# Two-layer cross-attention: constants and inputs of the last stage prepared during layer 1's attention, statistics read from PSUM, normalisation on ScalarE

**Profiler page.** The page is one execution under the profiler, slowest core; times in us unless marked ns, Lnnn a source line. Parts: engine busy times, 40 slices in busy tenths (PEclk is TensorE's granted clock), DMA queues, the critical chain, the costliest instruction groups (busy, mean ns, idle before and its releaser), DMA issues. The chain is left out here.

```text
span 1840.1 us, 39004 instructions
## 1 busy us (share of the span) xinstructions
PE 1626.7 (88%) x14676; PEld 694.6 (38%) x14676; DVE 1426.3 (78%) x1690; ACT 1268.5 (69%) x1864; POOL 246.1 (13%) x596
## 2 busy tenths in 40 slices
PE   6999479899986999289999999999999999999966
PEld 5666134444432443023333333333333333333326
DVE  3777556666634665599999999999999999999928
ACT  2333157677763774068888888888888888888870
POOL 2454301111102021300000000000000000000002
PEclk9999589999997999589999999999999999999998
DMA  5998665545511341212211212212122222221101
GB/s 159 276 279 258 165 149 109 116 106 107 116 40 61 124 134 23 55 37 41 41 40 40 42 41 41 41 41 41 42 42 41 42 42 42 42 42 41 32 24 46
DMA packets 227122, 147.27 MB, mean 80 GB/s; under 512 B 160021, under 2 KB 202133, under 8 KB 226918
## 3 DMA queue, kind: packets, MB, share of 16 engines
q1 hardware_dynamic: 219622, 127.05, 28.7%
q0 software_dynamic: 7296, 17.57, 3.2%
HBM read 103.72 MB, written 36.60 MB: 76 GB/s over the span
## 5 line engine op out<-in xcount | busy, mean ns | idle before, releaser
L1228 ACT ACTIVATE a_probs<-a_psum 128x1024 f32<-128x1024 f32 (+2 forms) x1376 | 1050.6, 806 | 228.6 <-PE a_psum L1121 119.2
L1347 DVE TENSOR_REDUCE a_m_two<-a_psum 128x1 f32<-128x1024 f32 (+1 forms) x768 | 829.8, 1108 | 125.3 <-PE a_psum L1083 117.6
L1083 PE MATMUL a_psum<-a_keys,a_queries 48*128 48x512 bf16 (+2 forms) x2560 | 476.4, 339 | 93.1 <-DVE a_m_two L1347 26.3
L1133 PE MATMUL a_psum<-a_probs,a_values 128*32 128x256 f32 (+1 forms) x8192 | 557.8, 387 | 0.1
L1121 PE MATMUL a_psum<-a_queries,a_keys 50*128 50x512 bf16 (+1 forms) x1664 | 413.9, 384 | 14.2 <-ACT a_probs L1228 3.6
L1351 DVE TENSOR_REDUCE a_m_two<-a_psum 128x2 f32<-128x1024 f32 (+1 forms) x320 | 351.4, 1115 | 43.0 <-PE a_psum L1083 43.0
L1133 PEld LDWEIGHTS a_psum<-a_probs,a_values 128*32 128x32 f32 (+1 forms) x8192 | 211.2, 109 | 257.3 <-issue 168.7
L1083 PEld LDWEIGHTS a_psum<-a_keys,a_queries 48*128 48x128 bf16 (+1 forms) x2560 | 144.5, 95 | 296.3 <-DVE a_m_two L1347 94.5
L1121 PEld LDWEIGHTS a_psum<-a_queries,a_keys 50*128 50x128 bf16 (+1 forms) x1664 | 100.8, 94 | 255.1 <-ACT a_probs L1228 178.7
L1117 PE MATMUL a_psum<-a_queries,a_keys 99*128 99x256 bf16 x768 | 127.0, 281 | 35.6 <-DMA a_queries<-mrows 23.4
L905 POOL COPY a_values<-a_values_in 128x104 f32<-128x104 f32 (+1 forms) x96 | 33.3, 347 | 866.8 <-PE a_psum L1133 829.5
(11 more groups left out here) (120 smaller groups left out, 916.6 us busy)
## 6 DMA issues: line engine op xcount, KB each, us to landing
a_keys<-kp SPq DMA_DIRECT2D x768, 26.0 KB
proj_hT<-in_ctxT SPq DMA_DIRECT2D x16, 800.5 KB, 9.2
mid_mask<-in_mask SPq DMA_DIRECT2D x16, 800.5 KB, 4.3
kp<-proj_pc_k SPq DMA_DIRECT2D x32, 288.0 KB, 4.2
a_keys<-kp SPq DMA_DIRECT2D x32, 288.0 KB
v<-proj_vals POOLq DMA_DIRECT2D x8, 768.0 KB, 4.9
a_keys<-kp SPq DMA_DIRECT2D x32, 192.0 KB
a_queries<-qp SPq DMA_DIRECT2D x32, 192.0 KB
```

Source lines behind the costliest of these rows:

```text
L1083: mm = nc.tensor.matmul(max_psum[:, n % 2, i, at:at + keys_n], queries[slot][r0:r1, j, qb * P:(qb + 1) * P], keys[slot][r0:r1, j % KH, k0: ...
L1133: mm = nc.tensor.matmul(out_psum[32 * j:32 * j + 32, :], values[G % 2][0:rows, fast.FIRST // P + kb, j % KH, :], probs_ring[0:rows, 2 * kb ...
L1228: nc.scalar.activation(probs_ring[0:rows, halves[0]:halves[-1] + 1, :], buf[0:rows, 0:len(halves), :], ACT.Exp).then_inc(probs_ready, 1)
L1347: ins = dve.tensor_reduce(m_two[:, G % 2, jq, at:at + 1], buf, AX.XY, ALU.max)
```

**Timings so far.**

| | before |
|---|---|
| device time, median of 3 runs | 1848.81 us (1845.68 to 1854.12) |
| time of the profiled execution | 1841.83 us |
| span of the profile | 1840.1 us |
| mean granted TensorE clock | 0.957 |
| PE, DVE, ACT, POOL busy over the span | 88%, 78%, 69%, 13% |
| layer 1's attention, 764 to 1783 us: PE, DVE, ACT busy | 959.6, 935.0, 871.4 us |
| last stage, 1800 to 1840.1 us: PE, DVE, POOL, ACT busy | 24.9, 34.5, 12.0, 0.8 us |

**Reference program.**

```python
# layer 0: latents x (8x256x256) attend to [ctx (8x1601x256), x], 16 heads of 16
attn_out = attn_out @ out_w + out_b + residual
out = rmsnorm(attn_out, postnorm_w)
x = gelu(out @ mlp_w1 + mlp_b1) @ mlp_w2 + mlp_b2 + residual
# layer 1: x attends to ctx, 32 query heads of 8 over 8 key heads
scores = einsum('bkgld,bksd->bkgls', q, k) * scale + encoder_attention_mask
attn = softmax(scores); out = einsum('bkgls,bksd->bkgld', attn, v)
out = out.reshape(b, l, H) @ Wo + bo
x = out + hidden_state
mu = mean(x, axis=-1); var = mean((x - mu) ** 2, axis=-1)
return (x - mu) * rsqrt(var + 1e-6) * gamma + beta
```

**Modification.** The last stage's weights, bias, gamma and beta are loaded at the start of layer 1's attention. Behind its own work there, GpSimd makes the selection matrix and the identity and adds the output bias to the residual `x_T`; VectorE inverts the denominators of batches 0 to 3, loaded in the last batch's round. The last stage loads and inverts the other half. It works in groups of two tiles: VectorE reads the statistics straight from PSUM and makes a scale and a shift, and ScalarE writes the normalised tile from PSUM with them; beta is added two groups later. The wait for the middle stage's query stores moves from the end of its block to the places of layer 1's attention that need them, and the middle stage makes its selection matrix in four parts.

```diff
         def inputs_stored(eng):
 
-            if proj:
-                for i in range(2):
-                    proj.late_stored(eng, i, B // 2)
+            producer.late_stored(eng)
...
-                if following:
-                    following.load(sp, t, scratch["x_T"])
+                following.load(sp, t, scratch["x_T"])
...
+                        if not L0 and last and G == NG // 2:
+                            for i in range(2):
+                                sp.wait_ge(stored[i], 16 * STORES * (NG // 2) * (B // 2))
+                            following.load_den(sp, scratch, 0)
...
+                if not L0:
+                    following.prepare(pool, scratch["x_T"])
...
                 if not L0:
                     whole(B - 1, NG - 1)
+                    following.invert_den(dve, 0)
...
-def selection(pool, tile, sem, D):
+def selection(pool, tile, sem, D, first=0):
+
 
 
 
     heads, D_half = H // D, P // D
-    blocks = P // heads
     c = tile[:].rearrange("p (r i) n -> p r i n", i=HALVES)
+    blocks = c.shape[1]
+    start, made = D * heads * first, 3 * (first // blocks)
     pattern = [[D * heads, blocks], [D * D_half, HALVES], [1, P]]
     pool.memset(tile[:], 1.0).then_inc(sem, 1)
-    pool.wait_ge(sem, 1)
-    pool.affine_select(out=c, in_=c, compare_op=ALU.is_ge, fill=0.0, base=0, pattern=pattern, channel_multiplier=-D).then_inc(sem, 1)
-    pool.wait_ge(sem, 2)
-    pool.affine_select(out=c, in_=c, compare_op=ALU.is_ge, fill=0.0, base=D - 1,
+    pool.wait_ge(sem, made + 1)
+    pool.affine_select(out=c, in_=c, compare_op=ALU.is_ge, fill=0.0, base=start, pattern=pattern, channel_multiplier=-D).then_inc(sem, 1)
+    pool.wait_ge(sem, made + 2)
+    pool.affine_select(out=c, in_=c, compare_op=ALU.is_ge, fill=0.0, base=D - 1 - start,
                        pattern=[[-step, n] for step, n in pattern], channel_multiplier=D).then_inc(sem, 1)
...
+        self.q_stored = [sems.enter_context(nc.semaphore(f"mid_q_stored{i}")) for i in range(2)]
+        self.q_stored_pool = [sems.enter_context(nc.semaphore(f"mid_q_stored_pool{i}")) for i in range(2)]
+
+    def queries_stored(self, eng, i, chunks):
+
+        stores = G1 // 2 * CB
+        eng.wait_ge(self.q_stored[i], 16 * stores * chunks)
+        eng.wait_ge(self.q_stored_pool[i], 16 * stores * chunks)
+
+    def late_stored(self, eng):
+        for i in range(2):
+            self.queries_stored(eng, i, NCH // 2)
...
                 sp.wait_ge(flag_stored, 16)
-                for i in range(2):
-                    queries_stored(sp, i, NCH // 2)
 
...
             def _(pool):
+                selection(pool, chosen[:, 0:HALVES * CB], chosen_set, D0)
                 pool.memset(eps[:], EPS).then_inc(constants, 1)
                 pool.memset(mean_of[:], 1.0 / H).then_inc(constants, 1)
-                selection(pool, chosen, chosen_set, D0)
+                for c in range(1, NCH):
+                    selection(pool, chosen[:, HALVES * CB * c:HALVES * CB * (c + 1)], chosen_set, D0, CB * c)
...
-                        if c % 2 == 0:
-                            pe.wait_ge(chosen_set, 3)
-                            pe.wait_ge(inverted, 1)
+                        pe.wait_ge(chosen_set, 3 * (c + 1))
+                        pe.wait_ge(inverted, 1)
...
+class FinishInputs:
+
+
+    def __init__(self, nc, ctx):
+        sb = lambda name, shape: ctx.enter_context(nc.sbuf_tensor("fin_" + name, shape, F32))
+        sem = lambda name: ctx.enter_context(nc.semaphore("fin_" + name))
+        self.w_o, self.b_o = sb("w_o", [P, HALVES, H]), sb("b_o", [P, HALVES])
+        self.gamma, self.beta = sb("gamma", [P, H]), sb("beta", [P, H])
+        self.chosen, self.ident, self.den = sb("chosen", [P, B, P]), sb("ident", [P, P]), sb("den", [P, 2, SQ])
+        self.loaded, self.chosen_set, self.ident_done, self.x_biased = sem("loaded"), sem("chosen_set"), sem("ident_done"), sem("x_biased")
+        self.den_in = [sem(f"den_in{i}") for i in range(2)]
+        self.inverted = sem("inverted")
+        self.LOADS = 4
+
+    def load(self, sp, t, x_T):
+        row = lambda name: t[name].rearrange("(a n) -> a n", a=1).to_broadcast([P, H])
+        for dst, src in ((self.w_o[:], t["ow1"].rearrange("(i p) n -> p i n", p=P)), (self.b_o[:], t["ob1"]),
+                         (self.gamma[:], row("gamma")), (self.beta[:], row("beta"))):
+            sp.dma_start(dst, src).then_inc(self.loaded, 16)
+
+    def load_den(self, sp, scratch, i):
+        sp.dma_start(self.den[:, i], scratch["den1"][4 * i:4 * i + 4].rearrange("b h q -> (b h) q")).then_inc(self.den_in[i], 16)
+
+    def invert_den(self, dve, i):
+        dve.wait_ge(self.den_in[i], 16)
+        dve.reciprocal(self.den[:, i], self.den[:, i]).then_inc(self.inverted, 1)
+
+    def prepare(self, pool, x_T):
+        selection(pool, self.chosen, self.chosen_set, D1)
+        identity(pool, self.ident, self.ident_done)
+        pool.wait_ge(self.loaded, 16 * self.LOADS)
+        for i in range(HALVES):
+            for b in range(B):
+                pool.tensor_scalar(x_T[:, i, b], x_T[:, i, b], self.b_o[:, i:i + 1], None, ALU.add).then_inc(self.x_biased, 1)
+
+
+def finish(nc, t, scratch, out, inputs):
 
     with ExitStack() as ctx:
         sb = lambda name, shape, dt: ctx.enter_context(nc.sbuf_tensor("fin_" + name, shape, dt))
         sem = lambda name: ctx.enter_context(nc.semaphore("fin_" + name))
         psum = ctx.enter_context(nc.psum_tensor("fin_psum", [P, 8, 512], F32))
-        w_o = sb("w_o", [P, HALVES, H], F32)
-        b_o, gamma, beta = sb("b_o", [P, H], F32), sb("gamma", [P, H], F32), sb("beta", [P, H], F32)
-        attn_T = scratch["attn_T"]
-        den = sb("den", [P, 2, SQ], F32)
-        chosen = sb("chosen", [P, B, P], F32)
-        x_T = scratch["x_T"]
-        ident = sb("ident", [P, P], F32)
+        attn_T, x_T = scratch["attn_T"], scratch["x_T"]
+        w_o, chosen, den, ident = inputs.w_o, inputs.chosen, inputs.den, inputs.ident
         y = sb("y", [P, NT, H], F32)
         stats = sb("stats", [P, NT, 6], F32)
         mean_var = sb("mean_var", [P, NT, 2], F32)
         std = sb("std", [P, NT], F32)
-        ident_done = sem("ident_done")
-        den_in, chosen_set, den_inverted = sem("den_in"), sem("chosen_set"), sem("den_inverted")
+        shift = sb("shift", [P, NT], F32)
         spread, multiplied = sem("spread"), sem("multiplied")
-        proj_in, affine_in = sem("proj_in"), sem("affine_in")
-        proj_full, proj_read, stat_step, eps_added = sem("proj_full"), sem("proj_read"), sem("stat_step"), sem("eps_added")
-        root, inverted, normed = sem("root"), sem("inverted"), sem("normed")
-        scaled, shifted, stored = sem("scaled"), sem("shifted"), sem("stored")
+        proj_full, stat_step, eps_added, root, scaled_by, shifted_by = [sem(name) for name in
+                                                                       ("proj_full", "stat_step", "eps_added", "root", "scaled_by", "shifted_by")]
+        normed, scaled, shifted, stored = sem("normed"), sem("scaled"), sem("shifted"), sem("stored")
+        RING = 6
 
         with nc.Block() as block:
             @block.sync
             def _(sp):
-                row = lambda name: t[name].rearrange("(a n) -> a n", a=1).to_broadcast([P, H])
-
-                sp.dma_start(den[:], scratch["den1"].rearrange("(c b) h q -> (b h) c q", c=2)).then_inc(den_in, 16)
-                sp.dma_start(w_o[:], t["ow1"].rearrange("(i p) n -> p i n", p=P)).then_inc(proj_in, 16)
-                sp.dma_start(b_o[:], row("ob1")).then_inc(proj_in, 16)
-                sp.dma_start(gamma[:], row("gamma")).then_inc(affine_in, 16)
-                sp.dma_start(beta[:], row("beta")).then_inc(affine_in, 16)
+                inputs.load_den(sp, scratch, 1)
                 for b in range(B):
                     sp.wait_ge(shifted, QB * (b + 1))
                     sp.dma_start(out[b].rearrange("(a p) h -> p a h", p=P), y[:, b * QB:(b + 1) * QB]).then_inc(stored, 16)
@@ -1797,15 +1844,10 @@
 
             @block.gpsimd
             def _(pool):
-                selection(pool, chosen, chosen_set, D1)
-                identity(pool, ident, ident_done)
-
-                for c in range(NCH):
-                    for T in range(c * CT, (c + 1) * CT):
-                        if T == 0:
-                            pool.wait_ge(affine_in, 32)
-                        pool.wait_ge(normed, T + 1)
-                        pool.tensor_tensor(y[:, T], y[:, T], gamma[:], ALU.mult).then_inc(scaled, 1)
+                pool.wait_ge(inputs.loaded, 16 * inputs.LOADS)
+                for T in range(NT):
+                    pool.wait_ge(normed, T + 1)
+                    pool.tensor_tensor(y[:, T], y[:, T], inputs.gamma[:], ALU.mult).then_inc(scaled, 1)
 
             @block.tensor
             def _(pe):
@@ -1815,89 +1857,87 @@
                         n = HALVES * c + i
                         if n >= 2:
```

(157 more changed lines are left out.)

2 lines of the change are left out of this document (1 added, 1 removed).

**After the run.** The edit saved 0.86% of the run time.

The changed kernel took 1832.76 us (median of 5 runs, 1831.98 to 1833.87) where the kernel before took 1848.06 us on the same chip (5 runs, 1845.68 to 1854.12). The ratio is 0.9914, with a 95% interval of 0.9895 to 0.9932: 15.3 us less.

What follows compares the result with a forecast made beforehand. One chain was taken to set the time, with VectorE setting the last stage's end. Savings of 6.2 + 9.4 + 2.4 + 1.5 = 19.5 us gave about 1829.5 us; forecast 1830 us, between 1822 and 1840.

Steps and rivals of the forecast that it cites:

- Start of the last stage: Start of the last block: denominators' load (2.86 us) and inversion (3.36 us) no longer delay the first matmuls; 6.2 us saved.
- The tiles: Rest of the last stage: VectorE sets the end and loses bias add and normalising pass; net 9.4 us saved.
- 0.67 us a tile: Last stage: TensorE's time per tile as read from the chain, claimed to stay under VectorE's new pace of 1.5 us.
- the forecast's terms: VectorE's work in the last stage: minus 5.4 us bias add and 8.8 us normalising, plus 2.4 us small operations and 1.7 us reciprocal.
- the way through ScalarE at the end: Tail of the last stage: an added hop through ScalarE, costing about 0.7 us.
- the forecast's model: Last stage: VectorE alone sets the pace, almost without gaps, while TensorE and GpSimd stay under its 1.5 us; net 9.4 us saved.
- Start of the middle stage: First matmul waits for a quarter of the selection matrix, not all of it (ready 560.83 us; reciprocal 558.45 us): 2.4 us saved.
- The step into attention: Middle stage to layer 1's attention: the next block need not wait for query stores to land; an estimated 1.5 us saved.
- GpSimd's work moved into attention: Layer 1's attention: GpSimd's added work falls into the 30 us it idles before attention ends, and delays nobody.
- change of rhythm of 3%: Long attention: moved buffers and extra loads make 3% on its 1,019 us, giving 1860 us; chance of slower 0.03.

**Why the forecast of 1830 us was right in direction and range, and where its steps missed.**

The change took 15.3 us off (ratio 0.9914, 0.9895 to 0.9932), to 1832.76 us; the forecast's sum was 19.5 us. The main cause is the last block, whose span fell from 52.1 to 39.5 us. That is 12.6 us, 5.8 us at its start and 6.7 us among its tiles; the other stretches whose code the change touches differed by under 3 us each. "Variants" below are the changed kernel with one of its parts undone or left out.

**Start of the last stage, forecast 6.2 us: right.** From the block's start to VectorE's first work on a tile 13.1 us became 7.3 us. With the denominators loaded and inverted late again, and nothing else undone, it was 13.1 us once more, and the whole block 5.0 us longer. So load (2.9 us) and reciprocal (3.4 us) did stand on the path, and 0.8 us of that is paid back later, by the second half's reciprocal of 1.7 us among the tiles. The first 16 matmul records behind them took 5.35 to 6.58 us in the kernels traced, at different granted clocks, so this figure is good to about 1 us.

**The tiles, forecast 9.4 us: 6.7 us.** From VectorE's first operation on a tile to its last beta add 36.3 us became 29.6 us. The forecast took VectorE for the engine that sets the pace after the change as well, and TensorE for an engine at 0.67 us a tile. This is the step that failed. The 0.67 us is half a tile: the chain shows 0.45 + 0.22 us for four matmul records of the projection and two of the residual, and each tile has eight and four. The first tile's statistics start at 1798.43 us and the second's at 1799.77 us, 1.34 us apart. The groups show it too: 19.5 us for the projection and 12.4 us for the residual in 16 tiles, 2.0 us a tile when overlaps are counted twice, and beside them 9.6 us for spreading the denominators. TensorE was busy from 1791.39 to 1822.77 us with less than 1 us of idle time, which makes 31.4 us of a block of 39.5 us.

VectorE's time among the tiles closes the sum. The rows run from its first operation on a tile to its last, before and after the change (stretch and length, then busy us with counts of TensorE, its weight loads, VectorE, ScalarE and GpSimd, then TensorE's granted clock, the DMA share and GB/s):

```profile
1801.10:1837.45 36.35, 23.83 (x197) 23.04 (x195) 33.94 (x92) 0.82 (x4) 12.01 (x16) 0.87 0.13 44
1798.43:1828.06 29.63, 23.78 (x196) 22.99 (x194) 24.32 (x77) 9.79 (x24) 11.79 (x16) 0.97 0.19 63
```

VectorE lost 9.6 us of work, where the forecast's terms make 10.1 us, and idled 2.9 us more, where the forecast had 0.7 us for the way through ScalarE at the end. 9.6 - 2.9 is the 6.7 us measured. The idle time grew mainly because VectorE's waits for TensorE rose from 1.4 to 3.5 us, a term that the forecast had put at nothing, and because it now waits 0.8 us for GpSimd at the end. With the residual's two matmuls left out, which relieves TensorE, the tiles took 27.4 us instead of 29.6 us, and VectorE's waits for tiles fell to 0.7 us. That is 8.9 us less than before the change, near the 9.4 us of the forecast's model.

The same limit hides part of each single step. With the bias add back on VectorE the tiles grew by 2.0 us, for 16 adds of 0.34 us, or 5.4 us. With the normalising pass back on it they grew by 1.7 us, for 16 passes of 0.50 us less eight shifts of 0.16 us, or 6.7 us. VectorE's idle time took up 2.1 and 2.6 us of that. The rest is mainly that its beta and epsilon adds, 9.9 us busy in the changed kernel, took 7.9 and 8.1 us in these two, as they met GpSimd's multiplications less often. In the kernel before, VectorE did both and was the limit, busy for 33.9 of 36.3 us. Taking both off moved the limit to TensorE for about two thirds of the tiles' time, and two groups of VectorE with 6.5 and 8.8 us of busy time bought 6.7 us among the tiles.

**Start of the middle stage, forecast 2.4 us: right at the first matmul, kept or lost behind it by the granted clock.** The forecast let the stage's first matmul start when the reciprocal is done, and not when the whole selection matrix is. In the changed kernel that matmul came 4.0 us after the block's start instead of 6.2 us, and it waited for the reciprocal instead of the selection matrix. With this part alone in the kernel before, the first matmul moved in the same way, but the time was not distinguishable (ratio 0.9986, 0.9963 to 1.0008), and the block lasted 192.4 us against 192.7 us. The next eight matmul records, the output projection's, took 3.67 us at a granted clock of 1.00 in the changed kernel and four of its variants. They took 6.13 us at 0.60 with this part alone, and 5.64 us with the bias add back on VectorE. So they ended 11.9 to 12.3 us after the block's start in five traces with the early matrix and 14.2 to 14.7 us in two, against 14.6 us in the kernel before. Some 80 us into the block five of these seven traces have a group of four records at 3.1 to 3.2 us, where the other two and the kernel before have 1.88 us; the mean granted clock from 60 to 88 us was 0.88 in those five and 0.94 in the others. These two stretches account, within 0.5 us, for the block's 190.1 to 193.3 us in the seven traces. What makes the clock rise sooner in one execution than in another was not found; the forecast had no term for it.

**The step into attention, forecast 1.5 us: wrong.** That was the price given to waiting until the query stores have landed. From GpSimd's last store issue to its first memset in the next block 4.0 us passed before and 4.2 us after. With the wait put back alone it was 4.2 us as well. The wait for the landed stores was not what ended last. TensorE's first matmul of the attention came 16.0 us after that store issue in all three. What fills the 4.2 us was not isolated; it lies in the way from one block to the next, behind GpSimd's own issues. The forecast's 1.5 us was an estimate that no row of the trace showed: it read a gap in a timeline as the price of the one wait that the program has there.

**GpSimd's work moved into attention, forecast free: right.** Its selection matrix, identity and 16 bias adds ran from 1760.3 to 1778.7 us and were done 7 us before attention's last copy. Attention's 1033.1 us lies 1.4 us over the 1031.7 us before, and the variants had 1031.7 to 1033.3 us. The feared change of rhythm of 3% did not come.

The spans of the two profiled executions differ by 9.5 us and the medians by 15.3 us. The stretch ahead of the middle stage, where the code is untouched, was 4.1 us longer in the changed kernel's execution; without it the pair differs by 13.6 us. The changed kernel with the store wait put back, which costs nothing by its trace, took 12.0 us less than runs of the kernel before beside it (1829.04 against 1841.05 us, ratio 0.9938, 0.9913 to 0.9962). So the two comparisons give 12 to 15 us, the traces place 12.6 us of it in the last block, and what lies above 13.6 us has no place in them. The forecast's 19.5 us was too large by 4 to 8 us, mainly in the tiles and in the step into attention, and its range from 1822 to 1840 us was wide enough to hold that.

**What to carry to other kernels.**

When a tuned stage loses work on its busiest engine, count the next engine's work per tile from its number of instructions and its groups, and check it with the distance between two tiles' starts, as a pair of entries in the chain may be half a tile. The gain ends where that engine's pace begins. A wait in the program is worth something only if it ends last: put it back alone and look at the gap. An earlier start at a place where TensorE has idled is worth only what the clock leaves of it: look at the granted clock behind it in several executions. Where untouched stages scatter by more than the change is worth, compare stretches between fixed events and not the spans.

**What was not expected of the hardware.**

VectorE's beta adds, with two inputs in SBUF, took 0.76 us a pair while GpSimd was idle and 1.28 us a pair while GpSimd multiplied by gamma. The changed kernel's rows of VectorE and GpSimd, a pair alone and then a pair against GpSimd, one by one:

```profile
1808.44 0.76 DVE L1907 TENSOR_TENSOR fin_y<-fin_y,fin_beta 128x256 f32<-128x256 f32 x2
...
1820.93 0.41 DVE L1907 TENSOR_TENSOR fin_y<-fin_y,fin_beta 128x256 f32<-128x256 f32 x1
1820.95 0.98 POOL L1850 TENSOR_TENSOR fin_y<-fin_y,fin_gamma 128x256 f32<-128x256 f32 x1
1821.27 0.94 DVE L1907 TENSOR_TENSOR fin_y<-fin_y,fin_beta 128x256 f32<-128x256 f32 x1
```

The two took turns. GpSimd's multiplication, 0.73 us elsewhere, took 0.98 us, as if held for a part of the first add, and the second add ended at 1822.21 us, 0.28 us after that multiplication. A tiny operation of VectorE met the same thing, the epsilon add on 128x2 elements, which took 0.17 us when GpSimd was idle:

```profile
1810.83 0.73 POOL L1850 TENSOR_TENSOR fin_y<-fin_y,fin_gamma 128x256 f32<-128x256 f32 x1
1811.04 0.54 DVE L1931 TENSOR_SCALAR fin_std<-fin_mean_var 128x2 f32<-128x2 f32 x1
```

It ended at 1811.58 us, 0.02 us behind GpSimd's multiplication. Over the block the epsilon adds took 2.3 us where eight of 0.17 us make 1.4 us. With the normalising pass on VectorE the two engines fell apart in time: the epsilon adds took 1.3 us and all beta pairs but the last ones 0.75 us. The Trainium skill, "SBUF — State Buffer", section "SBUF: two separate sides", states that a VectorE operation with two SBUF inputs and a GpSimd operation that reads SBUF share a pair of ports as an exclusive lock, and that the one that comes second is held off altogether. The beta adds' rows agree with that.

The last block's first 16 spreading matmul records took 5.67 us in the changed kernel, and 6.35 us with the store wait put back, whose code here is the same. The mean granted clock from the block's start to the first statistics was 0.71 and 0.65; the extremes were 5.35 us at 0.77, with the normalising pass on VectorE, and 6.58 us at 0.60, with the residual's matmuls left out. The granted clock by stretches in the changed kernel (stretch and length, then busy us with counts of TensorE, its weight loads, VectorE, ScalarE and GpSimd, then TensorE's clock, the DMA share and GB/s):

```profile
1790.00:1793.00 3.00, 1.61 (x4) 1.37 (x5) 0.00 (x0) 1.28 (x1) 0.00 (x0) 0.50 0.16 48
1793.00:1797.00 4.00, 4.00 (x15) 3.19 (x14) 2.07 (x3) 0.00 (x0) 0.00 (x0) 0.70 0.00 0
1797.00:1801.00 4.00, 4.00 (x38) 4.00 (x37) 2.20 (x7) 0.20 (x1) 0.00 (x0) 1.00 0.00 0
```

TensorE had idled 5.7 us before its first matmul of the block, and works at half its full clock, the 1.2 GHz level, at first. The start of the block took 7.0 to 8.0 us in the kernels with the early denominators. When the clock rises differs between executions of the same code: in the middle stage the same eight records took 3.67 us in some traces and 5.64 us in another. What an earlier start is worth differs with it.
